# Windowed-attention kernel: Q and K products on four quarters of the array, V products on two row halves, V evicted in two operations

## The chip, the cores and the metric

The kernel runs on all 8 NeuronCores of one Trainium2 chip. Each core has five engines that run unsynchronised and meet at semaphores: TensorE (PE, with a path of its own for loading the stationary operand, PEld), VectorE (DVE), ScalarE (ACT), GpSimd (POOL) and SyncE (SP), which here only issues DMAs. The batch of 8192 images is cut into eight parts of 1024, one for each core, and the cores don't talk to each other. The metric is the device time of the slowest core, in microseconds.

## The reference, cut to what matters

Each image is 9x9 pixels of 64 channels. It is normalised in groups of two channels, projected to Q, K and V with 4 heads of 16, cut into 16 overlapping windows of 3x3 pixels, and attended within each window. The windows are summed back onto the image, and a small two-layer net with a layer norm and a GELU follows.

```
qkv = jnp.einsum('bhwc,oc->bhwo', x, w_qkv)          # x after the group norm, 64 -> 3 * 64
win = qkv[:, ri[:, None, :, None], ri[None, :, None, :], :]
q, k, v = jnp.split(win.reshape(b, 16, 9, 192), 3, axis=-1)
attn = jnp.einsum('bhwid,bhwjd->bhwij', q, k) * HEAD_DIM ** (-0.5) + bias
attn = jax.nn.softmax(attn, axis=-1)
out = jnp.einsum('bhwij,bhwjd->bhwid', attn, v)
canvas = canvas.at[:, ri[:, None, :, None], ri[None, :, None, :], :].add(tmp)   # tmp: out, by window
h1 = jnp.einsum('bhwc,oc->bhwo', canvas, w1) + b1    # 64 -> 32, then layer norm and gelu
return x + jnp.einsum('bhwc,oc->bhwo', gelu(ln(h1)), w2) + b2
```

All of it is in float32. The part that the change touches is the first line: three products with a contraction over 64 channels.

## The kernel before, in words

A core takes its 1024 images in 64 steps of 16 (`NSTEP`). A step has two halves, j = 0 and 1, of 8 images each: 4 pairs (`PAIRS`), two images to a pair. The two images of a pair lie one above the other, channels 0 to 63 of the one on partitions 0 to 63 of `xn`, the other's on partitions 64 to 127. Along the free dimension a pair has 90 columns (`GP`), so that half a step is 360 columns (`QCOLS`).

The array multiplies 128 rows by up to 128 columns. To keep two stacked images apart, the weights are laid out block by block with zeros between: `wqk_s` is 128x256 (K and Q, each 128x128 with two 64x64 blocks of zeros), `wv_s` is 128x128 with zeros likewise. `project_qk` (L712) makes two products of 360 columns for each j, K into the bank `KB` of PSUM and Q into the bank `QB`. `project_v` (L726) makes four for each j: the stationary operand is a pair's 128x90 block of `xn`, `wv_s` streams, and V of all four pairs comes to lie in the bank `VK`, which is also K's bank: V is evicted before K is written, and K before the next V.

Each float32 product shows in the profile as two records, but a transpose as one: the four products of L726 are x8 and the two of L712 are x4 for each j.

ScalarE evicts: V in one operation of 90x512 (L433, `copy_v`), K in four operations of 32 partitions each (L443, `copy_k`), which also spread the heads over a masked tile, Q in two (L422, `copy_q`), turned weights (L456), attention results (L463) and the hidden layer (L473). It also computes the exponentials (L449) and, for two steps at a time every second iteration, the GELU (L487), each with a load of its table. It issues the loads of x (L480). VectorE makes the group statistics (L569 to L591), softmax's shift and sums (L599 to L619), the sum over windows (L628), and adds the output (L653, `add_y`). GpSimd multiplies and takes powers. SyncE moves V, the weights and the attention results through memory.

Every engine has its own order, written out by hand in a function `iteration(t)`. Iteration t works on several steps at once, with lags of 1 (projection), 2 (scores), 3 (turned weights and attention), 5, 6 (hidden layer) and 8 (output). TensorE goes through four rounds r = 0 to 3 in an iteration. Round by round in the steady state, with the lines: r = 0: L761, L744 (scores, j = 0), L702 (transposes of x), L726 (V, j = 0), L798 (hidden layer, waits for the sum over windows), L775 (attention); r = 1: L761, L712 (K and Q, j = 0), L823 (output), L805 (variance), L775; r = 2: L761, L744 (j = 1), L702, L726 (V, j = 1), L775; r = 3: L761, L712 (K and Q, j = 1), L823, L812, L775.

Of the kernel's matmuls, L744 and L775 already put their outputs on 32-partition strips of PSUM, and L798 on two 64-partition halves; each takes all 128 rows of the array. L702, L712, L726, L761, L805, L812 and L823 use its whole width.

The semaphores on which the change bears are these. `project_qk` waits for `v_copied[j]` (V is evicted from the bank that K will overwrite), `q_copied[1-j]` and `x_normed[j]`. `project_v` waits for `k_copied[1-j]`. `output` writes the bank `YB` (columns 0 to 255 and 256 to 511), and `add_y` reads it and raises `y_added`.

## Time and profile before

Three runs took 1155.69, 1157.13 and 1157.73 us, a median of 1157.13 us. The profiled execution took 1154.39 us. Its slowest core, core 5, spans 1152.1 us from the first instruction to the last; the other 2.3 us lie around it. The cores span 1140.5 to 1152.1 us, and their mean granted TensorE clock is 0.987 to 0.995 of full speed.

| What | Of the span of core 5 |
|---|---|
| TensorE weight loads busy | 76%, 21790 records |
| ScalarE busy | 75%, 866.5 us |
| GpSimd busy | 77%, 886.2 us |
| L443, eviction of K | 236.2 us in 512 operations, 461 ns each |
| L712, K and Q products | 178.4 us in 512 records, 471 ns each |
| L726, V products | 136.1 us in 1024 records, 276 ns each |
| DMA queues of SyncE and ScalarE | 63.1% and 8.4% of 16 engines |

In a table of this kind busy time is a share over everything that the engine does, and says nothing of who waits for whom. Records of matmuls overlap, since the array is a pipeline: a record of L712 lasts 466 to 468 ns while the next one starts 0.3 us after it. So what a block of matmuls costs is read from the start of the block to the start of the next one in the timeline, and what it is worth from the chain of waits, which goes back from the last instruction, at each step to what released it. In the chain a block's time runs from the end of the one before it to its own end.

### The profile page before, as it was taken

What the parts mean: (1) busy time and instruction counts of PE and PEld (TensorE: products, weight loads), DVE (VectorE), ACT (ScalarE), POOL (GpSimd) and SP (SyncE); (2) the same over time, 40 slices, a digit from 0 to 9 for tenths busy, and PEclk for the clock granted to TensorE, in tenths of its full rate; (3) what the DMA queues carried; (4) which work ended last, traced back from release to release, by engine and by line L of the source; (5) the groups of instructions that cost most, each with busy time, mean ns of one, the idle gap of its engine ahead of it and who ended that gap; (6) DMA issues with size and microseconds to landing.
All of it is one profiled execution on the core that took longest, in us unless ns stands there. A gap on an engine that the chain in (4) does not pass through costs nothing.

```text
span 1152.0 us, 54421 instructions; the slowest of 8 cores (1140.5 to 1152.1 us)
## 1 busy us (share of the span) xinstructions
PE 1042.8 (91%) x21790; PEld 876.6 (76%) x21790; DVE 963.3 (84%) x2891; ACT 866.5 (75%) x1726; POOL 886.2 (77%) x1163
## 2 busy tenths in 40 slices
PE   8988988999999999999898999899999999999977
PEld 7777877777877777777777777777778777777765
DVE  6988888888889888988888888888988988888732
ACT  4877787787788887778777778778778887877730
POOL 4768778778877877887877887887787787788632
PEclk9999999999999999999999999999999999999997
DMA  3577677778778777877777877777877777786662
GB/s 83 133 178 199 177 190 202 192 193 208 204 198 203 196 195 203 204 198 188 210 178 197 209 192 183 212 197 193 211 194 194 206 203 195 194 213 181 183 165 78
DMA packets 278509, 216.96 MB, mean 188 GB/s; under 512 B 107506, under 2 KB 242162, under 8 KB 278260
## 3 DMA queue, kind: packets, MB, share of 16 engines
q1 hardware_dynamic: 193012, 192.25, 63.1%
q10 hardware_dynamic: 85248, 21.24, 8.4%
q8 instruction: 174, 2.85, 1.1%
q14 instruction: 75, 0.61, 0.2%
HBM read 93.07 MB, written 82.58 MB: 152 GB/s over the span
## 4 chain that ended last, share of the span: by engine, by line
PE 41%; DVE 21%; issue 11%; SPq 10%; ACT 8%; DMA 4%; ACTq 3%; POOL 0%; DVEq 0%
PE ps L775 7%; PE ps L761 6%; PE ps L712 6%; PE ps L744 6%; DVE prob L609 5%; PE ps L823 5%; SPq L249 4%; ACTq L480 3%; PE ps L798 3%; DMA turned<-flat 3%; DVE canvas L628 3%; SPq L259 3%; PE ps L726 3%; PE ps L805 2%; DVE top L602 2%
## 5 line engine op out<-in xcount | busy, mean ns | idle before, releaser
L355 POOL TENSOR_TENSOR wgt<-prob,total 128x144 f32<-128x144 f32 x512 | 254.0, 527 | 4.4 <-DVE total L619 4.4
L443 ACT ACTIVATE kmask<-ps 32x360 f32<-32x360 f32 x512 | 236.2, 461 | 15.7 <-PE ps L712 11.2
L775 PE MATMUL ps<-turned,vd 128*32 128x72 f32 x8192 | 198.7, 236 | 38.1 <-DMA turned<-flat 36.0
L775 PEld LDWEIGHTS ps<-turned,vd 128*32 128x32 f32 x8192 | 161.6, 147 | 63.9 <-DMA turned<-flat 44.8
L609 DVE TENSOR_TENSOR prob<-score,top 128x288 f32<-128x288 f32 x256 | 186.0, 766 | 4.4
L712 PE MATMUL ps<-xn,wqk_s 128*128 128x360 f32 x512 | 178.4, 471 | 8.4 <-ACT vnat L433 8.0
L329 POOL TENSOR_TENSOR gn_rstd<-gn_var,minus_half 128x4 f32<-128x4 f32 x128 | 129.6, 1012 | 63.8 <-DVE gn_var L586 55.1
L449 ACT ACTIVATE prob<-prob 128x576 f32<-128x576 f32 x128 | 88.0, 687 | 113.5 <-issue 66.3
L365 POOL TENSOR_TENSOR hid_sq<-hid 128x324 f32<-128x324 f32 x64 | 54.4, 850 | 151.4 <-ACT hid L473 151.4
L761 PE MATMUL ps<-cst,wgt 128*128 128x128 f32 x1024 | 168.4, 287 | 0.5 <-ACT flat L456 0.5
L422 ACT ACTIVATE qbd<-ps,cst 128x480 f32<-128x480 f32 x256 | 159.2, 677 | 3.2
L369 POOL TENSOR_TENSOR ln_rstd<-ln_var,minus_half 108x12 f32<-108x12 f32 x64 | 145.3, 2270 | 11.9 <-DVE ln_var L638 11.8
L726 PE MATMUL ps<-wv_s,xn 128*90 128x128 f32 x1024 | 136.1, 276 | 6.8 <-ACT kmask L443 5.3
L744 PE MATMUL ps<-kmask,qbd 128*30 128x60 f32 x8192 | 141.8, 222 | 0.0
L339 POOL TENSOR_TENSOR xn<-xc,gn_rstd 128x180 f32<-128x180 f32 x256 | 127.0, 517 | 17.3 <-issue 0.4
L744 PEld LDWEIGHTS ps<-kmask,qbd 128*30 128x30 f32 x8192 | 121.3, 109 | 21.8 <-issue 21.6
L599 DVE TENSOR_TENSOR score<-ps,bias_s 128x480 f32<-128x480 f32 x128 | 83.2, 650 | 62.8 <-PE ps L744 62.7
L653 DVE TENSOR_TENSOR xres<-ps,xres 108x512 f32<-108x512 f32 (+1 forms) x128 | 70.5, 551 | 71.9 <-PE ps L823 71.9
L387 POOL TENSOR_TENSOR xres<-xin,b_row 108x768 f32<-108x768 f32 x64 | 129.8, 2027 | 0.0
L726 PEld LDWEIGHTS ps<-wv_s,xn 128*90 128x90 f32 x1024 | 117.1, 160 | 12.7 <-issue 11.9
L463 ACT ACTIVATE att<-ps 128x288 f32<-128x288 f32 x256 | 104.3, 407 | 29.0 <-PE ps L775 22.1
L761 PEld LDWEIGHTS ps<-cst,wgt 128*128 128x128 f32 x1024 | 108.0, 141 | 19.7 <-issue 0.8
(52 smaller groups left out, 1809.9 us busy)
## 6 DMA issues: line engine op xcount, KB each, us to landing
turned<-flat SPq DMA_DIRECT2D x512, 72.0 KB, 3.7
o_scr<-att SPq DMA_DIRECT2D x128, 288.0 KB, 4.7
canvas<-o_scr SPq DMA_DIRECT2D x64, 576.0 KB, 5.4
vd<-v_scr SPq DMA_DIRECT2D x512, 64.0 KB, 2.8
v_scr<-vnat SPq DMA_DIRECT2D x64, 360.0 KB, 3.9
xin<-in_x ACTq DMA_DIRECT2D x192, 108.0 KB
out_y<-xres SPq DMA_DIRECT2D x64, 324.0 KB
cst<-in_consts SPq DMA_DIRECT2D x1, 131.0 KB, 2.8
```

Source lines behind the costliest of these rows:

```text
L329: nc.gpsimd.tensor_tensor(gn_rstd[:, at], gn_var[:, at], minus_half[:, 0:4], ALU.pow).then_inc(gn_rstd_ready[j], 1)
L355: ins = nc.gpsimd.tensor_tensor(view(wgt[j], 0, P, w * PAIRS * P + hh * KEYS + 2 * w, (BLOCK, 16), (5, 3), (1, 3)), view(prob[j], 0, P, hh ...
L369: nc.gpsimd.tensor_tensor(ln_rstd[0:PART, :], ln_var[0:PART, :], minus_half[0:PART, 0:PARTS * 4], ALU.pow).then_inc(ln_rstd_ready, 1)
L387: nc.gpsimd.tensor_tensor(view(xres[s % RING], 0, XROWS, 0, (C, XPARTS), (XPARTS * C, 4), (1, C)), view(xin[s % XRING], 0, XROWS, 0, (4 * ...
L422: ins = nc.scalar.activation(view(qbd[j], 0, P, h * UNIT, (8 * UNIT, 8), (2 * UNIT, 4), (1, UNIT)), view(ps, 0, P, QB, (GP // 2, 8), (10, ...
L443: ins = nc.scalar.activation(kmask[j][n * 32:n * 32 + 32, n * QCOLS:(n + 1) * QCOLS], ps[n * 32:n * 32 + 32, KB:KB + QCOLS], ACT.Copy)
L609: ins = nc.vector.tensor_tensor(view(prob[j], 0, P, w * NT, (18, 32), (3, 3), (1, 3)), view(score[j], 0, P, 2 * w, (UNIT, 32), (5, 3), (1, ...
L712: ins = nc.tensor.matmul(ps[:, to:to + QCOLS], wqk_s[:, n * P:(n + 1) * P], xn[s % 2][:, j * QCOLS:(j + 1) * QCOLS], start=True, stop=True)
L726: ins = nc.tensor.matmul(view(ps, 0, GP, VK + kk * 4 * C + rr * 4, (VREST // 2, 2 * HD), (1, 4)), xn[s % 2][:, at:at + GP], wv_s[:, :], st ...
L744: ins = nc.tensor.matmul(view(ps, 32 * a, 2 * UNIT, to, (8 * UNIT, 2), (1, 2 * UNIT)), qbd[j][:, at:at + 2 * UNIT], view(kmask[j], 0, P, k ...
L761: ins = nc.tensor.transpose(ps[:, to:to + P], wgt[r // 2][:, at:at + P], order[w])
L775: ins = nc.tensor.matmul(view(ps, 64 * e + 32 * hp, 32, OB + a * 4 * NT, (16 * NT, 2), (1, 4 * NT)), view(vd[s % VRING], 0, P, at, (VREST, ...
```

## The change

K and Q are no longer two products with 128x128 weights that are half zeros. Each becomes two products of a 64x64 block: image e's channels (array rows 64e to 64e+63) times the 64 output channels, 360 columns. Q of image e goes to the PSUM partitions 64e to 64e+63 of bank `QB`, and K of image e to the other half, 64(1-e) and up, of bank `KB`. Four products with four different pairs of row half and column half follow each other. `copy_k` reads its 32 partitions from the other half accordingly.

V is no longer four products of a 128x90 stationary block with 128 streamed columns, but eight of a 64x90 block with 64 streamed columns: image 0's on the upper row half into the bank `VK`, image 1's on the lower row half into the upper half of the bank `YB`. `copy_v` evicts the two in two operations of 90x256. Since V now shares a bank with the output, `project_v` waits for `y_added[1-j]` as well. The dummy products that keep the array busy while the pipeline fills go to `HB` instead of `YB`. The weights are stored without their zeros.

```diff
+        VB = (VK, YB + BANK // 2)
@@ copy_v
-                nc.scalar.activation(view(vnat[q], 0, GP, j * VREST // 2, (VREST, 4 * HD), (1, VREST // 2)),
-                                     view(ps, 0, GP, VK, (VREST // 2, 4 * HD), (1, VREST // 2)), ACT.Copy).then_inc(v_copied[j], 1)
+                for e in range(2):
+                    ins = nc.scalar.activation(view(vnat[q], 0, GP, j * VREST // 2 + e, (VREST, 4 * HD), (2, VREST // 4)),
+                                               view(ps, 0, GP, VB[e], (VREST // 4, 4 * HD), (1, VREST // 4)), ACT.Copy)
+                ins.then_inc(v_copied[j], 1)
@@ copy_k
-                                               ps[n * 32:n * 32 + 32, KB:KB + QCOLS], ACT.Copy)
+                                               ps[(n ^ 2) * 32:(n ^ 2) * 32 + 32, KB:KB + QCOLS], ACT.Copy)
@@ project_qk
                 for n, to in ((1, KB), (0, QB)):
-                    ins = nc.tensor.matmul(ps[:, to:to + QCOLS], wqk_s[:, n * P:(n + 1) * P],
-                                           xn[s % 2][:, j * QCOLS:(j + 1) * QCOLS], start=True, stop=True)
+                    for e in range(2):
+                        half = n ^ e
+                        ins = nc.tensor.matmul(ps[64 * half:64 * half + 64, to:to + QCOLS], wqk_s[64 * e:64 * e + 64, n * C:(n + 1) * C],
+                                               xn[s % 2][64 * e:64 * e + 64, j * QCOLS:(j + 1) * QCOLS], start=True, stop=True)
@@ project_v
                 after(pe, k_copied[1 - j], s + j)
+                after(pe, y_added[1 - j], s + 1 + j - LAG_OUT)
...
-                    ins = nc.tensor.matmul(view(ps, 0, GP, VK + kk * 4 * C + rr * 4, (VREST // 2, 2 * HD), (1, 4)),
-                                           xn[s % 2][:, at:at + GP], wv_s[:, :], start=True, stop=True)
+                    for e in range(2):
+                        rows = slice(64 * e, 64 * e + 64)
+                        ins = nc.tensor.matmul(view(ps, 0, GP, VB[e] + kk * 2 * C + rr * 2, (VREST // 4, 2 * HD), (1, 2)),
+                                               xn[s % 2][rows, at:at + GP], wv_s[rows, :], start=True, stop=True)
@@ weights on the host
-            wqk[e, :, n, e] = w[n].reshape(2, 2, HD, C).transpose(3, 1, 0, 2)
-        wv[e, :, :, :, :, e] = w[2].reshape(2, 2, HD, C).transpose(3, 1, 2, 0)
+            wqk[e, :, n] = w[n].reshape(2, 2, HD, C).transpose(3, 1, 0, 2)
+        wv[e] = w[2].reshape(2, 2, HD, C).transpose(3, 1, 2, 0)
```

Nothing changes places in any engine's order; the blocks only get more members. On TensorE, in rounds r = 2 and 3 of a steady iteration, the kernel before has this (L726 makes V, L712 makes K and Q):

```order
L761 MATMUL ps<-cst,wgt 128x128 x4
L744 MATMUL ps<-kmask,qbd 30x2x30 x32
L702 MATMUL ps<-ident,xin 128x108 x3
L726 MATMUL ps<-wv_s,xn 90x32x4 x4
L775 MATMUL ps<-turned,vd 32x2x36 x16
L761 MATMUL ps<-cst,wgt 128x128 x4
L712 MATMUL ps<-xn,wqk_s 128x360 x2
L823 MATMUL ps<-w_s,act_hid 108x256
```

In the changed kernel the same place reads as follows (its lines are 3 to 8 higher: L734 is V, L717 K and Q):

```order
L769 MATMUL ps<-cst,wgt 128x128 x4
L752 MATMUL ps<-kmask,qbd 30x2x30 x32
L705 MATMUL ps<-ident,xin 128x108 x3
L734 MATMUL ps<-wv_s,xn 90x32x2 x8
L783 MATMUL ps<-turned,vd 32x2x36 x16
L769 MATMUL ps<-cst,wgt 128x128 x4
L717 MATMUL ps<-xn,wqk_s 64x360 x4
L831 MATMUL ps<-w_s,act_hid 108x256
```

V now has eight products of half the columns, and K and Q four on 64 partitions of PSUM; the blocks around them are the same. On ScalarE, where an iteration with the GELU begins, the kernel before has:

```order
L463 ACTIVATE att<-ps 128x9x2x16
L456 ACTIVATE flat<-ps 128x288
L487 ACT_TABLE_LOAD
L487 ACTIVATE act_hid<-hid_sc,lnb,lng 128x324 x2
L433 ACTIVATE vnat<-ps 90x64x8
L473 ACTIVATE hid<-ps,b_mid 128x324
```

And the changed kernel:

```order
L466 ACTIVATE att<-ps 128x9x2x16
L459 ACTIVATE flat<-ps 128x288
L490 ACT_TABLE_LOAD
L490 ACTIVATE act_hid<-hid_sc,lnb,lng 128x324 x2
L435 ACTIVATE vnat<-ps 90x64x4 x2
L476 ACTIVATE hid<-ps,b_mid 128x324
```

The eviction of V (L433, then L435) is two operations of half the width, in the same place.

## Rows read from the trace of the kernel before

**Rows 1.** Page, part 1: busy time of each engine.

```profile
PE 1042.8 (91%) x21790; PEld 876.6 (76%) x21790; DVE 963.3 (84%) x2891; ACT 866.5 (75%) x1726; POOL 886.2 (77%) x1163
```

**Rows 2.** Chain of waits over the whole span, shares by line.

```profile
by line: issue 11.9%; PE ps L775 7.8%; PE ps L712 7.0%; PE ps L761 6.3%; DVE prob L609 5.9%; PE ps L744 5.7%; PE ps L823 4.9%; ACTq L480 3.9%; DVE canvas L628 3.8%; PE ps L798 3.3%; ACT L487 2.6%; PE ps L805 2.6%; DVE top L602 2.4%; PE ps L
```

**Rows 3.** The same chain, 580 to 634 us: start us, length us, what.

```profile
586.54 0.31 ACT flat L456
...
595.77 0.58 ACT vnat L433
...
596.48 1.45 PE ps L712 x4
...
601.72 0.67 DVE score L599
...
610.82 1.07 PE ps L798 x20
...
613.20 1.21 PE ps L712 x4
...
618.50 0.88 PE ps L726 x8
...
620.70 0.31 ACT flat L456
```

**Rows 4.** Timeline of TensorE, 599.9 to 605.2 us: start us, us busy, what.

```profile
599.90 0.65 PE L761 MATMUL ps<-cst,wgt 128*128 128x128 f32 x4
600.49 1.09 PE L744 MATMUL ps<-kmask,qbd 128*30 128x60 f32 x64
601.51 0.50 PE L702 MATMUL ps<-ident,xin 108*128 108x108 f32 x3
601.84 1.04 PE L726 MATMUL ps<-wv_s,xn 128*90 128x128 f32 x8
602.81 0.78 PE L775 MATMUL ps<-turned,vd 128*32 128x72 f32 x32
603.52 0.66 PE L761 MATMUL ps<-cst,wgt 128*128 128x128 f32 x4
604.02 1.38 PE L712 MATMUL ps<-xn,wqk_s 128*128 128x360 f32 x4
605.23 0.59 PE L823 MATMUL ps<-w_s,act_hid 128*108 128x256 f32 x2
```

**Rows 5.** The same view, 610.8 to 615.7 us.

```profile
615.11 0.64 PE L805 MATMUL ps<-cst,hid_sq 128*108 128x4 f32 x6
...
615.68 0.79 PE L775 MATMUL ps<-turned,vd 128*32 128x72 f32 x32
```

**Rows 6.** Timeline of ScalarE, 592.6 to 596.3 us, an iteration with the GELU.

```profile
592.62 0.41 ACT L463 ACTIVATE att<-ps 128x288 f32<-128x288 f32 x1
592.91 0.42 ACT L456 ACTIVATE flat<-ps 128x288 f32<-128x288 f32 x1
...
595.77 0.57 ACT L433 ACTIVATE vnat<-ps 90x512 f32<-90x512 f32 x1
596.25 0.51 ACT L473 ACTIVATE hid<-ps,b_mid 128x324 f32<-128x324 f32 x1
```

**Rows 7.** Waits over the span: us in total, times, longest us.

```profile
PE ps L798 <- DVE canvas L628: 51.0, 58, 2.0
...
PE ps L775 <- DMA turned<-flat: 24.7, 28, 5.3
...
PE ps L712 <- ACT vnat L433: 9.2, 24, 1.5
...
PE ps L726 <- ACT kmask L443: 3.6, 9, 1.0
```

**Rows 8.** Timeline, 607 to 609 us: the add that V will wait for, and V.

```profile
607.19 0.41 DVE L653 TENSOR_TENSOR xres<-ps,xres 108x256 f32<-108x256 f32 x1
...
608.96 1.08 PE L726 MATMUL ps<-wv_s,xn 128*90 128x128 f32 x8
```

More of the change, by code:

```diff
@@ L104, in build_windowed_attention @@
         minus_half = sb("minus_half", PARTS * 4)
-        wqk_s = sb("wqk_s", 2 * P)
-        wv_s = sb("wv_s", P)
+        wqk_s = sb("wqk_s", P)
+        wv_s = sb("wv_s", C)
         cst = sb("cst", consts.shape[1])
@@ L838, in iteration @@
                     j = r // 2
-                    keep_awake(FILLING, t, YB)
+                    keep_awake(FILLING, t, HB)
                     if runs(t - LAG_TURN):
@@ L868, in iteration @@
                         attend(late, (r - ATTEND) % 4)
-            keep_awake((7,), 0, YB)
+            keep_awake((7,), 0, HB)
             whole(iteration)
@@ L882 @@
     w = np.asarray(L0_conv_w_qkv).reshape(3, HEADS, HD, C)
-    wqk, wv = np.zeros((2, C, 2, 2, 2, 2, HD), f32), np.zeros((2, C, 2, HD, 2, 2), f32)
+    wqk, wv = np.zeros((2, C, 2, 2, 2, HD), f32), np.zeros((2, C, 2, HD, 2), f32)
     for e in range(2):
         for n in range(2):
-            wqk[e, :, n, e] = w[n].reshape(2, 2, HD, C).transpose(3, 1, 0, 2)
-        wv[e, :, :, :, :, e] = w[2].reshape(2, 2, HD, C).transpose(3, 1, 2, 0)
+            wqk[e, :, n] = w[n].reshape(2, 2, HD, C).transpose(3, 1, 0, 2)
+        wv[e] = w[2].reshape(2, 2, HD, C).transpose(3, 1, 2, 0)
     pos = np.asarray(L0_conv_pos_embedding)
@@ L921 @@
         "x": np.ascontiguousarray(x),
-        "wqk": wqk.reshape(P, 2 * P),
-        "wv": wv.reshape(P, P),
+        "wqk": wqk.reshape(P, P),
+        "wv": wv.reshape(P, C),
         "bias_tab": bias_tab.reshape(P, 15),
```

## The prediction

> **What bounds the kernel now.** I began with the busy shares [rows 1]. TensorE's 1042.8 us look like the bound, but four engines stand at 75 to 91% and each waits for the others, so I went on to the chain of waits. By line, K and Q (L712) have 7.0% of it [rows 2], or 0.070 x 1152.1 = 80.6 us. The reader is to see that no engine holds the chain alone: it must be followed through one period.
>
> The period is two iterations, since the GELU comes every second one: from a turned weight's eviction at 586.54 us to the same at 620.70 us, 34.2 us [rows 3]. First ScalarE runs through, from 586.54 to the end of V's eviction at 596.35 us. It releases K and Q, j = 0, at 596.48 us, and TensorE goes on to the scores. VectorE takes over at 601.72 us and holds the chain to the start of the hidden layer at 610.82 us. From there it is TensorE again, with K and Q, j = 0, at 613.20 us and V, j = 1, at 618.50 us, until 620.70 us. So of a period's four L712 blocks two are on the chain, of its four L726 blocks one, and of its four evictions of V one. With 1.45 us for an L712 that ScalarE released (24 such waits, [rows 7]) and 1.21 us for the others [rows 3], the 80.6 us are 24 x 1.45 = 34.8 us and 45.8 / 1.21 = 38 calls.
>
> **The change part by part.** K and Q: a block's x4 records start at 604.02 us and the next block at 605.23 us [rows 4], 1.21 us or 0.302 us for a record of 360 columns. That is 0.84 ns a column. The change makes x8 records of 360 columns. If they ran one by one they would take 2.42 us; what matters is how many run side by side. Before shows this for strips that differ in their columns only: the scores' 64 records of 60 columns would take 64 x 60 x 0.84 = 3.2 us alone and take 601.51 - 600.49 = 1.02 us; the attention's 32 of 72 columns would take 1.94 us and take 0.71 us [rows 4]. Both are close to four at a time. Quarters that differ in their rows don't occur. I take four at a time for them too, which leaves two rounds: 0.60 us.
>
> Against that stands the way in and out. The same x4 block of L761 takes 0.50 us up to L712 (603.52 to 604.02 us) and 0.59 us up to the scores, which are in strips (599.90 to 600.49 us) [rows 4]. So going from whole width to strips costs about 0.10 us. The first weight load of a new block can't be made ahead either: L761 at 0.50 us after the attention is 0.07 us over 4 x 128 columns x 0.84 ns = 0.43 us. I take 0.16 us for each change of layout. L712 now stands between blocks of whole width (L761 before, L823 after), so it gets two of these: 0.60 + 0.32 = 0.92 us for 1.21 us, a saving of 0.29 us. Where it waits for ScalarE the way in is hidden: now 1.45 us; then 0.60 us, 0.21 us for the pipeline and the first load (0.24 us now, with a load twice as wide) and 0.16 us for the way out, 0.97 us, a saving of about 0.47 us. On the chain: 38 x 0.29 + 24 x 0.47 = 22.3 us.
>
> The Trainium skill, TensorEngine Tiling (Array Packing), section Tiling Modes (Key Properties), says that changing the tiling mode drains the engine. By that rule each L712 pays twice, and the trace agrees that there is such a cost, 0.10 us between the two L761 blocks [rows 4]; without it L712 would save 0.61 us a call.
>
> V: 601.84 to 602.81 us is 0.97 us, of which 0.10 us is the way out into strips, which stays; 0.87 us is x8 of 128 columns [rows 4]. The change streams 64 columns at a time, 0.054 us, so the weight load of 90 columns will set the pace. The nearest row is L805, whose records stream 4 columns after a load of 108: 615.11 to 615.68 us less 0.10 us for the way out is 0.47 us for six, of which the first costs little, 0.09 us each [rows 5]; 90 / 108 of it is 0.08 us. With the two row halves side by side x16 records are 8 rounds, 0.64 us, and a new way in 0.16 us, 0.80 us in all: 0.07 us saved. V is 0.88 us of each period's chain [rows 3], some 30 times: 2 us. Bounds: 8 x 0.054 = 0.43 us, if loads hide (13 us saved), and 16 x 0.08 + 0.16 = 1.44 us, if the halves take turns (17 us lost).
>
> V's eviction: neighbouring ScalarE operations overlap. A 288-column one takes 0.41 us by itself, but the next starts after 0.29 us (592.62 to 592.91 us), and after the 512-column one after 0.48 us (595.77 to 596.25 us) [rows 6]. Two of 256 columns at 0.27 us each are 0.54 us, 0.05 us more than now. On the chain once a period directly, and once through the eviction at 586.54 us, which V's other eviction precedes: 24 x 2 x 0.05 = 2.4 us. Bounds: nothing, and 2 x 0.38 - 0.60 = 0.16 us if the two don't overlap, 8 us.
>
> V's new wait: the add that it needs ends at 607.60 us, V starts at 608.96 us [rows 8], 1.36 us later. Even a V that comes 0.3 us earlier finds it done; I cost it at nothing. If that cover went, what is queued behind V on TensorE would be late, the hidden layer (j = 0) above all, which now waits for VectorE anyway, 51.0 us in 58 times [rows 7]. K read from other partitions: the same operations at the same sizes, nothing. Smaller weights and the fill's other bank: nothing.
>
> The off-chain blocks (L712 for j = 1, V for j = 0) get shorter too, but their time goes into the waits for the window sums and for the turned weights, 51.0 and 24.7 us [rows 7].
>
> Sum: 22.3 + 2 - 2.4 = 21.9 us, from the profiled execution's 1154.4 us to 1132.5 us. The median of the runs is 2.7 us above that execution, so the forecast is 1135 us. It stands as long as nothing else takes over: VectorE has 963.3 us of work and ScalarE 866.5 us and the issue of the loads, both below it.
>
> **The rivals.** *The row halves that share a bank take turns* (slower). K of both images goes into one bank, from different row halves; Q likewise. If two row halves can't write one bank at once, K of image 0 runs alone (two records), then K of image 1 beside Q of image 0, then Q of image 1 alone: six rounds, 6 x 0.302 + 0.32 = 2.13 us for 1.21 us. That is 38 x 0.92 + 24 x 0.74 = 53 us more; with V and its eviction nearly even 1157.1 + 53 = 1210 us. It decides from (1.21 - 0.32) / 0.302 = 2.9 rounds on. For it: no row of before shows two row halves at work together. Against it: the strips, which write one bank at a time as well (the scores, all into one), come close to four at a time. The Trainium skill, in the same page's section Restrictions and Gotchas (PSUM Pressure), says that different row tiles can't access the same PSUM bank simultaneously; taken literally that is this rival. The two here write different partitions of it, and no row of before settles it.
>
> *Another chain takes over.* ScalarE is nearly without a pause from 586.54 to 596.35 us, and gets longer. If what TensorE saves in the iteration with the GELU is waited away for ScalarE, one L712 in a period keeps its saving: 38 x 0.29 - 24 x 2 x 0.05 = 8.6 us, or 3 us with evictions that don't overlap: 1149 to 1154 us. For it: L712 waits for V's eviction already, 24 times [rows 7]. Against it: those L712 stand behind the eviction, so their saving comes after ScalarE and is not waited away in that block.
>
> *The ways in and out are free*, or the loads hide: L712 saves 0.61 us each, 62 x 0.61 = 38 us, V up to 13 us: 1106 us, with other engines in the way rather 1115 us. Against it: the two L761 blocks.
>
> *The halves don't run side by side at all*, so that the change doesn't do what it says: x8 in turn is 2.74 us for 1.21 us, x16 of V 0.57 us more. At 62 x 1.5 + 30 x 0.57 = 110 us the forecast would be 1267 us, and more, since the off-chain blocks no longer fit into TensorE's 109 us of idle time [rows 1].
>
> **How the numbers follow.** Forecast 0.58; takes turns 0.10; another chain 0.17; free ways 0.10; nothing side by side 0.05. What a measurement can tell from no change is 0.2%, 2.3 us. Faster holds the forecast, the free ways and over half of the other chain: 0.78. Same: 0.05, its rest. Slower: 0.17, the two row cases and 0.02 for an unseen loss. The range leaves out the row cases and the far end of the free ways, and takes in the other chain's upper end and some loss: 1116 to 1160 us.
>
> **What would show it.** K and Q: eight records, next block 0.92 us after the first one's start, with starts in groups of four within some tens of ns; 2.1 us means turns. V: 16 records and 0.9 us to the next block. The eviction: two operations of 0.38 us, the second 0.27 us after the first. The period: 33.5 us instead of 34.2 us. The chain by line: L712's share down from 7.0% to about 5%. Wrong would be a period that doesn't shrink although the blocks do (another chain), or more idle time of TensorE before L712 on ScalarE than 9.2 us by more than a few us.

## The result, and the profile after

The change makes the kernel slower. Four runs of the changed kernel took 1170.8 to 1178.5 us, median 1172.68 us; the kernel before, on the same chips, 1154.4 to 1157.7 us, median 1156.41 us. The ratio is 1.0145, with a 95% interval of 1.0107 to 1.0183. The forecast was 1135 us and its range ended at 1160 us. The profiled execution took 1174.23 us, of which its slowest core, core 2, spans 1172.4 us.

The first look is at the cores (span, granted TensorE clock):

```profile
core 2: 1172.4 us, clock 0.960
...
core 4: 1162.4 us, clock 0.959
...
core 7: 1162.7 us, clock 0.971
```

All eight span 1161.5 to 1172.4 us, 11 to 28 us more than the same cores before, and all have a clock of 0.959 to 0.971 where before had 0.987 to 0.995. That is a thing that the prediction never spoke of.

Part 1 of the page, against [rows 1], and part 4, the chain of waits, against [rows 2]:

```profile
PE 1022.1 (87%) x23326; PEld 810.2 (69%) x23326; DVE 974.6 (83%) x2891; ACT 887.9 (76%) x1854; POOL 886.2 (76%) x1163
...
PE 39%; DVE 21%; SPq 12%; issue 10%; ACT 9%; DMA 5%; ACTq 3%; POOL 0%; DVEq 0%
PE ps L783 8%; PE ps L769 7%; PE ps L752 6%; DVE prob L612 6%; SPq L250 5%; PE ps L831 5%; DMA turned<-flat 4%; PE ps L806 4%; PE ps L717 3%; SPq L260 3%; ACTq L483 3%; DVE canvas L631 3%; PE ps L734 2%; DVE top L605 2%; PE ps L813 2%
```

The page of the kernel before has for its chain, by engine:

```profile
PE 41%; DVE 21%; issue 11%; SPq 10%; ACT 8%; DMA 4%; ACTq 3%; POOL 0%; DVEq 0%
```

TensorE's own work did get shorter: 20.7 us less busy, and K and Q (L717) have 3% of the chain where the same page before gives L712 6% (3.5% and 7.0% in the view of [rows 2]). What came in its place is SyncE's queue (SPq L250, L260: it issues the DMAs of V and of the turned weights), the wait for the turned weights (DMA turned<-flat) and a little ScalarE, which is 21.4 us busier. VectorE's share stays at 21%. The chains of all eight cores say the same more strongly: in the mean SyncE's queue goes from 59 to 122 us of the chain, VectorE from 326 to 254 us.

The blocks themselves, in TensorE's timeline, against [rows 4] and [rows 5]:

```profile
577.49 0.50 PE L705 MATMUL ps<-ident,xin 108*128 108x108 f32 x3
577.91 0.85 PE L734 MATMUL ps<-wv_s,xn 64*90 64x64 f32 x16
...
588.44 0.66 PE L769 MATMUL ps<-cst,wgt 128*128 128x128 f32 x4
589.03 0.53 PE L717 MATMUL ps<-xn,wqk_s 64*64 64x360 f32 x4
...
589.03 0.83 PE L717 MATMUL ps<-xn,wqk_s 64*64 64x360 f32 x8
589.79 1.17 PE L831 MATMUL ps<-w_s,act_hid 128*108 128x256 f32 x4
590.80 0.64 PE L813 MATMUL ps<-cst,hid_sq 128*108 128x4 f32 x6
```

The x4 row is the same view cut off at 589.20 us: by then four of the eight records had started. A record lasts 0.46 to 0.51 us, so the four run at once, and the second four behind them. Next block 0.76 us after the first start; before, 1.21 us. V has 16 records in 0.85 us, two at a time. The chain from 575 to 645 us (start, length, what), against [rows 3], shows both on the path that sets the end:

```profile
579.17 1.88 DVE prob L612 x2
...
586.72 1.07 PE ps L806 x20
...
589.10 0.76 PE ps L717 x8
589.86 1.10 PE ps L831 x4
...
595.36 2.57 DVE prob L612 x2
...
603.61 1.07 PE ps L806 x20
...
605.99 0.84 PE ps L717 x8
...
612.34 2.49 DVE prob L612 x2
...
620.52 1.07 PE ps L806 x20
...
627.97 0.79 PE ps L734 x16
...
639.91 0.64 ACT vnat L435 x2
640.68 0.83 PE ps L717 x8
```

L717 costs 0.76 to 0.84 us in the chain. But a period, from L806 at 586.72 us to L806 at 620.52 us, is 33.8 us, where 34.2 us were read before and 33.5 us were forecast; over many periods it did not shrink at all, as the count below shows. Part of the answer stands between them: the pair of subtractions L612 takes up to 2.57 us, where the chain before has

```profile
603.19 1.95 DVE prob L609 x2
```

The waits over the span, against [rows 7]:

```profile
PE ps L783 <- DMA turned<-flat: 55.2, 30, 6.7
...
ACT vnat L435 <- PE ps L734: 51.0, 40, 6.5
...
PE ps L806 <- DVE canvas L631: 42.1, 43, 2.9
...
PE ps L717 <- ACT vnat L435: 6.8, 12, 0.9
```

The wait for the sum over windows fell from 51.0 to 42.1 us and the wait for V's eviction from 9.2 to 6.8 us, 24 times to 12. The wait for the turned weights, one of the two places at which the prediction let time go without a price, rose from 24.7 to 55.2 us. What follows on such a wait is seen in TensorE's timeline from 439 us on (in brackets idle time and releaser), and in the same stretch cut into windows:

```profile
439.24 0.44 PE L820 MATMUL ps<-ident,ln_wide 108*128 108x108 f32 x3
442.30 0.80 PE L783 MATMUL ps<-turned,vd 128*32 128x72 f32 x32 [2.62 <-DMA turned<-flat]
443.03 1.12 PE L769 MATMUL ps<-cst,wgt 128*128 128x128 f32 x4
444.08 1.82 PE L752 MATMUL ps<-kmask,qbd 128*30 128x60 f32 x64
445.83 0.71 PE L705 MATMUL ps<-ident,xin 108*128 108x108 f32 x3
446.48 0.85 PE L734 MATMUL ps<-wv_s,xn 64*90 64x64 f32 x16
```

```profile
core 2: us, PE busy (x) PEld busy (x) DVE busy (x) ACT busy (x) POOL busy (x), PEclk, DMA share, GB/s
436.00:439.50 3.50, 2.94 (x51) 2.01 (x49) 3.39 (x10) 2.21 (x7) 3.50 (x6) 1.00 0.92 272
439.50:443.00 3.50, 0.88 (x34) 0.62 (x32) 2.95 (x12) 2.01 (x4) 2.96 (x4) 0.99 0.90 250
443.00:446.40 3.40, 3.40 (x79) 2.78 (x71) 2.17 (x6) 2.36 (x6) 2.04 (x4) 0.51 0.95 256
446.40:449.80 3.40, 3.40 (x78) 2.97 (x80) 3.21 (x17) 1.75 (x5) 0.73 (x1) 1.00 0.60 148
```

TensorE is busy for 0.88 of 3.50 us, and in the stretch after it the granted clock is 0.51, that is 1.2 GHz instead of 2.4. The same four L769 take 1.12 us instead of 0.66, the scores (L752) 1.82 instead of 1.09. Then the clock is back. The Trainium skill, TensorE: Matmul & The Clock Gate, Part 1 (What's actually happening), says that the array falls back to 1.2 GHz after idling; the trace agrees, 0.51 after the 2.62 us wait.

How often this happens I counted from the records of all 8 cores: steps 12 to 59 cut into pairs of iterations, each from the start of K and Q's block (j = 0) to the same block two iterations on, 192 pairs a kernel (188 in the changed one, as some starts are missing).

| Pairs of iterations | before | after |
|---|---|---|
| without a stretch at 1.2 GHz | 187, mean 33.92 us | 99, mean 33.98 us |
| with one | 5, mean 35.84 us | 89, mean 35.28 us |
| all | 33.97 us | 34.59 us |
| TensorE idle before the attention's products, a pair | 0.58 us | 1.74 us |

There are about 32 such pairs in a span. So the undisturbed pair is as long as before, where the prediction took 0.7 us off it, and all of the loss, 32 x 0.62 = 20 us, lies in pairs with a low clock. That is where the time is; whether the clock is its cause, or only stands beside it, is the question of the experiments. One thing more can be read from the traces of all eight cores: the stretches at 1.2 GHz lie in the chain of waits, 84 of 89 us a core in the changed kernel, and 73 us of these are TensorE's own work (19 us before). If TensorE takes up to twice as long there, at most (73 - 19) / 2 = 27 us of the chain are the clock's. That is an estimate of mine and a bound only, as another chain could take over.

### The profile page after: what moved, and what is told of

The parts are those of the page before. It is cut to its first block, busy times and chain, and to the rows that moved or that the text cites. A ratio compares the mean times of both kernels' runs of the same rounds, so it can differ in the third digit from the quotient of the medians.

```text
span 1172.4 us, 57621 instructions; the slowest of 8 cores (1161.5 to 1172.4 us)
## 1 busy us (share of the span) xinstructions
PE 1022.1 (87%) x23326; PEld 810.2 (69%) x23326; DVE 974.6 (83%) x2891; ACT 887.9 (76%) x1854; POOL 886.2 (76%) x1163
## 4 chain that ended last, share of the span: by engine, by line
PE 39%; DVE 21%; SPq 12%; issue 10%; ACT 9%; DMA 5%; ACTq 3%; POOL 0%; DVEq 0%
PE ps L783 8%; PE ps L769 7%; PE ps L752 6%; DVE prob L612 6%; SPq L250 5%; PE ps L831 5%; DMA turned<-flat 4%; PE ps L806 4%; PE ps L717 3%; SPq L260 3%; ACTq L483 3%; DVE canvas L631 3%; PE ps L734 2%; DVE top L605 2%; PE ps L813 2%
## 5 line engine op out<-in xcount | busy, mean ns | idle before, releaser
L783 PE MATMUL ps<-turned,vd 128*32 128x72 f32 x8192 | 206.0, 241 | 70.1 <-DMA turned<-flat 55.2
L356 POOL TENSOR_TENSOR wgt<-prob,total 128x144 f32<-128x144 f32 x512 | 254.6, 529 | 7.2 <-DVE total L622 7.2
L783 PEld LDWEIGHTS ps<-turned,vd 128*32 128x32 f32 x8192 | 167.0, 148 | 92.4 <-DMA turned<-flat 63.7
L612 DVE TENSOR_TENSOR prob<-score,top 128x288 f32<-128x288 f32 x256 | 195.8, 805 | 4.4
L769 PE MATMUL ps<-cst,wgt 128*128 128x128 f32 x1024 | 176.1, 297 | 1.7 <-issue 1.1
L370 POOL TENSOR_TENSOR ln_rstd<-ln_var,minus_half 108x12 f32<-108x12 f32 x64 | 145.3, 2271 | 19.2 <-DVE ln_var L641 18.8
L752 PE MATMUL ps<-kmask,qbd 128*30 128x60 f32 x8192 | 147.7, 226 | 3.4 <-issue 3.4
L752 PEld LDWEIGHTS ps<-kmask,qbd 128*30 128x30 f32 x8192 | 126.2, 112 | 27.3 <-issue 27.1
L656 DVE TENSOR_TENSOR xres<-ps,xres 108x512 f32<-108x512 f32 (+1 forms) x128 | 70.5, 551 | 70.6 <-PE ps L831 70.6
L769 PEld LDWEIGHTS ps<-cst,wgt 128*128 128x128 f32 x1024 | 112.9, 146 | 23.3 <-issue 5.6
L435 ACT ACTIVATE vnat<-ps 90x256 f32<-90x256 f32 x256 | 89.4, 417 | 51.4 <-PE ps L734 51.0
L831 PE MATMUL ps<-w_s,act_hid 128*108 128x256 f32 x384 | 124.4, 434 | 3.6 <-DVE xres L656 2.4
L831 PEld LDWEIGHTS ps<-w_s,act_hid 128*108 128x108 f32 x384 | 76.1, 230 | 71.4 <-issue 68.8
```

Source lines behind the costliest of these rows:

```text
L356: ins = nc.gpsimd.tensor_tensor(view(wgt[j], 0, P, w * PAIRS * P + hh * KEYS + 2 * w, (BLOCK, 16), (5, 3), (1, 3)), view(prob[j], 0, P, hh ...
L370: nc.gpsimd.tensor_tensor(ln_rstd[0:PART, :], ln_var[0:PART, :], minus_half[0:PART, 0:PARTS * 4], ALU.pow).then_inc(ln_rstd_ready, 1)
L612: ins = nc.vector.tensor_tensor(view(prob[j], 0, P, w * NT, (18, 32), (3, 3), (1, 3)), view(score[j], 0, P, 2 * w, (UNIT, 32), (5, 3), (1, ...
L752: ins = nc.tensor.matmul(view(ps, 32 * a, 2 * UNIT, to, (8 * UNIT, 2), (1, 2 * UNIT)), qbd[j][:, at:at + 2 * UNIT], view(kmask[j], 0, P, k ...
L769: ins = nc.tensor.transpose(ps[:, to:to + P], wgt[r // 2][:, at:at + P], order[w])
L783: ins = nc.tensor.matmul(view(ps, 64 * e + 32 * hp, 32, OB + a * 4 * NT, (16 * NT, 2), (1, 4 * NT)), view(vd[s % VRING], 0, P, at, (VREST, ...
```

## The experiments

Fourteen more kernels ran. "Span" and "clock" are means over all cores and timed runs, and "+" is the span's distance from the kernel before on the same chips (its mean span was 1148.1 to 1149.4 us, its clock 0.989 to 0.990). The span's mean is the finer ruler: the metric takes the slowest of eight cores, 6 to 10 us above it.

| Kernel | us, before beside it | ratio [95%] | span, + | clock |
|---|---|---|---|---|
| the change | 1172.7 / 1156.4 | 1.0145 [1.0107, 1.0183] | 1164.4, +16 | 0.966 |
| e2_v_only | 1167.3 / 1157.1 | 1.0089 [1.0062, 1.0115] | 1158.2, +8.8 | 0.981 |
| e3_qk_only | 1164.9 / 1157.1 | 1.0064 [1.0043, 1.0086] | 1155.2, +5.7 | 0.979 |
| e9_j0_quarters | 1158.0 / 1155.6 | 1.0014 [0.9996, 1.0032] | 1149.4, +0.9 | 0.986 |
| e11_split_evict | 1158.4 / 1155.6 | 1.0027 [1.0010, 1.0043] | 1151.8, +3.3 | 0.989 |
| e5_nopow_before | 1151.7 / 1156.4 | 0.9961 [0.9940, 0.9982] | 1142.4, -6.0 | 0.988 |
| e6_nopow_after | 1169.4 / 1156.4 | 1.0108 [1.0081, 1.0135] | 1157.2, +8.8 | 0.967 |
| e8_pool_before | 1155.8 / 1156.4 | 0.9978 [0.9948, 1.0008] | 1145.9, -2.5 | 0.987 |
| e7_pool_after | 1171.2 / 1156.4 | 1.0121 [1.0086, 1.0156] | 1161.6, +13.2 | 0.967 |
| e10_j0_quarters_pool | 1156.0 / 1155.6 | 1.0010 [0.9986, 1.0033] | 1145.2, -3.3 | 0.984 |
| e1_fill_2_4 | 1171.5 / 1157.1 | 1.0115 [1.0078, 1.0151] | 1163.5, +14.1 | 0.986 |
| e4_short_qk | 1162.1 / 1157.1 | 1.0047 [1.0030, 1.0064] | 1153.8, +4.4 | 0.966 |
| e12_fill_0_3 | 1170.9 / 1155.6 | 1.0129 [1.0097, 1.0160] | 1158.4, +9.9 | 0.982 |
| e13_short_qk_fill | 1161.4 / 1157.1 | 1.0042 [1.0025, 1.0058] | 1153.0, +4.8 | 0.977 |
| e14_before_fill | 1161.3 / 1157.1 | 1.0046 [1.0028, 1.0064] | 1152.9, +4.8 | 0.990 |

### The parts of the change alone

**V alone (e2) and K and Q alone (e3).** Each is the kernel before with one of the two parts of the diff: `project_v`, `copy_v` and their weights, or `project_qk`, `copy_k` and theirs.

> The changed kernel with K and Q again as two whole-width products: only V is on two row halves, in two banks, with two evictions and the new wait. Theory A: V's block is only 0.1 us shorter, idle time hardly grows: clock 0.98 to 0.99, 1154 to 1162 us. Rival (the second bank, the second eviction and the wait for the added output are what costs): 1165 to 1175 us.

> The kernel before with K and Q on the four quarters, V as before. Theory A: most of the idle time comes from here, so clock 0.96 to 0.975 and 1163 to 1173 us. Rival (V's part costs): clock 0.985 and 1140 to 1155 us.

For V alone theory A's range was missed and the rival's hit (1167.3 us); for K and Q alone theory A's time came out (1164.9 us), with a clock of 0.979, just above its range. Each part costs time by itself, 8.8 and 5.7 us of span, 14.5 together, close to the 16 us of the whole. So no meeting of the two, in the bank or in the new wait on `y_added`, is needed to explain the loss. In e3, which has no more work for any engine and less for TensorE, the time that should have been saved is gone and 5.7 us more with it.

**Quarters for j = 0 alone (e9).** Half the K and Q blocks are changed:

```diff
+                    if j == 1:
+                        ins = nc.tensor.matmul(ps[:, to:to + QCOLS], wqk_s[:, n * P:(n + 1) * P], ...)
+                        continue
```

> The kernel before with quarters only for K and Q of j = 0, the two blocks of a pair of iterations that its chain of waits goes through; K and Q of j = 1, ahead of the attention's wait for the turned weights, and all of V stay as before. Theory A (the clock falls where idle time gathers; the gain of the blocks is taken up by the held subtract and SyncE's queue): half the idle time added that the four quarters add, so clock 0.98 to 0.988, pairs at a full clock within 0.15 us of 33.85 us, time 1153 to 1161 us. Rival (the blocks on the chain do bring their 0.2 us each, and only the off-chain ones cost clock): 1140 to 1150 us.

Theory A's ranges hold: no change of time that can be measured, at a clock of 0.986, and an undisturbed pair of 33.91 us in the mean, 33.92 us before. Both L712 blocks that stand in a period's chain [rows 3] are blocks of j = 0; they are shorter now, and nothing comes of it.

**The eviction in two operations alone (e11).** The kernel before, with V's products untouched:

```diff
+                for e in range(2):
+                    ins = nc.scalar.activation(view(vnat[q], 0, GP, j * VREST // 2 + e, (VREST, 4 * HD), (2, VREST // 4)),
+                                               view(ps, 0, GP, VK + e, (VREST // 2, 4 * HD), (2, VREST // 4)), ACT.Copy)
+                ins.then_inc(v_copied[j], 1)
```

> The kernel before with V, from its one bank, evicted in two operations of 90x256. If V's two evictions are what makes the kernel with V alone on row halves slower at a full clock (34.05 against 33.85 us a pair): pairs here 33.95 to 34.1 us, time 1159 to 1165 us at an unchanged clock of 0.988. If that comes from the products on row halves: 1155 to 1159 us.

+3.3 us, with the clock of before: the term that the prediction had at 2.4 us. The undisturbed pair (34.06 us in the mean) is in the first range, the time of 1158.4 us in the second, so the expectation is met in part. The difference to e2 leaves 5.5 of its 8.8 us for V's products and their wait. Most of that lies again in pairs with a low clock, 39 in e2 and 11 here; the undisturbed pairs are 34.14 and 34.06 us.

### The loops that are nearly full

The undisturbed pair didn't shrink, so something else must hold it. In the stretch of the changed kernel's chain shown above VectorE's subtraction stands out. Its two operations of 288 columns in the timelines of VectorE and GpSimd:

```profile
578.38 0.75 DVE L605 TENSOR_REDUCE top<-score 128x64 f32<-128x576 f32 x1
579.17 1.88 DVE L612 TENSOR_TENSOR prob<-score,top 128x288 f32<-128x288 f32 x2
580.98 0.68 DVE L572 BATCH_NORM_STATS2 gn_st<-ps 128x6 f32<-128x81 f32 x4
...
578.00 0.82 POOL L377 TENSOR_TENSOR ln_wide<-ln_rstd,nought 108x384 f32<-108x384 f32 x1
578.79 1.95 POOL L356 TENSOR_TENSOR wgt<-prob,total 128x144 f32<-128x144 f32 x4
580.70 2.06 POOL L388 TENSOR_TENSOR xres<-xin,b_row 108x768 f32<-108x768 f32 x1
```

Beside GpSimd's multiplications L356 the pair takes 1.88 us; where they don't meet it takes 0.83 us (e7's timeline, below). Over the span, in the kernel before, then after, then e4 (ns, shortest, median, longest of one):

```profile
L609 DVE TENSOR_TENSOR prob<-score,top x256: 441/618/1767, 28.1 to 1092.9; 128x288 f32<-128x288 f32 x128
```

```profile
L612 DVE TENSOR_TENSOR prob<-score,top x256: 443/461/1968, 27.2 to 1112.8; 128x288 f32<-128x288 f32 x128
```

```profile
L609 DVE TENSOR_TENSOR prob<-score,top x256: 450/461/2361, 28.1 to 1100.5; 128x288 f32<-128x288 f32 x128
```

The longest goes from 1.77 to 1.97 and 2.36 us. The median falls, but the mean of one rises, 771, 805 and 869 ns. My reading, which I have not tested apart, is that the earlier the scores come, the more of the subtraction meets L355/L356. The mean of the held pairs of operations (those over 0.9 us, one in each iteration, steps 12 to 59, all cores) is 2.17 us before, 2.29 after, 2.41 in e3, 2.59 in e4. So some 0.1 to 0.4 us of what TensorE gives, in each iteration, is handed back here. The Trainium skill, SBUF — State Buffer, section SBUF: two separate sides, says that a VectorE operation with two SBUF inputs and a GpSimd operation that reads SBUF take a shared pair of ports as an exclusive lock, held for the whole instruction. These rows agree: 1.88 us against 0.83.

**GpSimd earlier (e7, e8, e10).** GpSimd multiplies the probabilities of j = 0 before its two powers instead of after them, in the changed kernel, the one before, and e9:

```diff
+                if runs(t - LAG_SCORE):
+                    weigh(t - LAG_SCORE, 0)
...
-                if runs(t - LAG_SCORE):
-                    weigh(t - LAG_SCORE, 0)
```

> The changed kernel with one change of order on GpSimd: the multiplications of softmax, j = 0, come before the power of the pixel variances and its widening, not behind them. Theory A': the subtract, j = 1, is not held by them any more or much less (below 1.5 us), and a pair of iterations gets 0.4 to 1.2 us shorter, 1130 to 1155 us; what is late instead is the layer norm's widening, and with it round 3 of TensorE. Rival (GpSimd is not in the loop): 1165 us or more.

> The kernel before with the same change of order on GpSimd. Theory A': shorter too, 1135 to 1155 us, but by less than the changed kernel gains, since TensorE's part of the loop is longer. Rival: 1155 us or more.

> The same, with GpSimd's multiplications of softmax, j = 0, ahead of the power of the pixel variances. Theory A: like the kernel before with that order, since ScalarE and SyncE's queue take over where VectorE lets go: pairs at a full clock 33.3 to 33.7 us, time 1148 to 1158 us. Rival (TensorE is what is left): 1135 to 1147 us.

Theory A' missed in e7 (1171.2 us) and just in e8 (1155.8 us), and the rival's ranges were hit; in e10 theory A was right (1156.0 us, pairs of 33.5 us in the median). In e7 the subtraction is free, as VectorE's timeline shows, and then GpSimd's:

```profile
577.42 0.83 DVE L612 TENSOR_TENSOR prob<-score,top 128x288 f32<-128x288 f32 x2
...
575.57 1.29 POOL L356 TENSOR_TENSOR wgt<-prob,total 128x144 f32<-128x144 f32 x3
576.82 2.27 POOL L370 TENSOR_TENSOR ln_rstd<-ln_var,minus_half 108x12 f32<-108x12 f32 x1
```

(L370, the power, does not hold it here.) Undisturbed pairs are 33.5 us in both e7 and e8, medians, against 33.9 and 33.8 us without the edit. The subtraction is worth 0.3 to 0.4 us a pair, but for both kernels alike: with it gone the changed kernel still isn't the faster one. e7's page says what its chain goes through then:

```profile
PE 26%; SPq 17%; ACT 16%; issue 12%; DMA 5%; ACTq 4%; DVE 2%; POOL 1%; POOLq 0%
```

SyncE's queue has 17% and ScalarE 16%. SyncE spends 80% of the steady stretch in issuing DMAs in the kernel before, 81% in the changed one and 83% in e7 (records of all cores). My theory that VectorE alone took the gain falls. Of the versions with all of their computation e8's median alone is below the kernel before, and its interval holds 1; in mean span e8 is 2.5 us below and e10, the same order with quarters for j = 0, 3.3 us below. These two spans differ by 0.8 us, no more than their spread.

**A shorter step on GpSimd (e5, e6).** The layer norm's power is replaced by a product, which leaves other numbers in its scale:

```diff
-                                        ALU.pow).then_inc(ln_rstd_ready, 1)
+                                        ALU.mult).then_inc(ln_rstd_ready, 1)
```

> The kernel before with GpSimd's power of the pixel variances (2.27 us an iteration) replaced by a multiplication of the same 12 columns (so the layer norm's scale is another). Theory A' (VectorE's subtract of softmax, j = 1, is held until GpSimd's multiplications, which follow that power, end; VectorE and GpSimd so form a loop of about 16.9 us an iteration that TensorE's savings can't shorten): the held subtract falls from 2.16 us towards 0.83 to 1.5 us, and a pair of iterations from 33.85 us by 0.5 to 1.5 us, time 1110 to 1140 us. Rival (GpSimd is not in the loop): the subtract gets shorter or not, the pair of iterations stays within 0.2 us of 33.85 us, time 1150 us or more.

> The changed kernel with the same replacement on GpSimd. Theory A': with the loop open the shorter K and Q blocks reach the time: pairs of iterations at a full clock 0.3 to 0.7 us shorter than those of the kernel before with the same replacement, and the time at or below that kernel's, minus what low clock still costs. Rival (the change costs by its changes of layout and evictions): it stays 10 to 20 us slower than that kernel.

Both gain, 6.0 and 7.2 us of span, so GpSimd has a part in what holds the period, about equally in both kernels; the distance between them stays (14.8 us). The clock stays too, 0.988 and 0.967. But theory A' asked for far more: the power falls from 2.27 to 0.22 us and GpSimd has 155 us less to do in e5, yet the held subtraction only goes from 2.17 to 2.07 us, the undisturbed pair from 33.92 to 33.69 us, and the time, 1151.7 us, is in the rival's range. In e6 theory A' is missed as well: its undisturbed pair is 33.67 us where e5's is 33.69 us, and it stays 17.7 us slower than e5, as its rival said.

### The clock

**K and Q of half the columns (e4).** The kernel before, whole width, no quarters, no split eviction; only 180 of the 360 columns of K and Q are computed:

```diff
+                cols = QCOLS if s < 1 else QCOLS // 2
```

> The kernel before, whole width throughout, but from the second step on the K and Q products stream 180 of their 360 columns (the other half of K and Q is left out), so that a block takes 0.6 us instead of 1.2 us with no change of layout. Theory A: shorter blocks alone bring the same: idle time up by 20 to 40 us, clock 0.96 to 0.975, time 1155 to 1175 us. Theories B and C: no quarters and no layout change, so the saving arrives: clock 0.985 or more, and 0.6 us on 62 calls of the chain less, about 1120 to 1125 us.

This is the run that decides most. TensorE has less to do, as in the change (993.1 us busy), and nothing else is touched. Theory A came out: the kernel gets slower, 1162.1 us and +4.4 us of span, and the clock falls to 0.966, exactly as in the changed kernel. Neither the quarters nor the change of layout is needed for that. Two blocks of a period's chain are 0.6 us shorter each, but the undisturbed pair only goes from 33.92 to 33.67 us; 109 of 192 pairs have a stretch at 1.2 GHz, and these take 34.41 us. Its timeline of TensorE and the windows around it:

```profile
590.48 1.08 PE L727 MATMUL ps<-wv_s,xn 128*90 128x128 f32 x8
593.53 1.59 PE L799 MATMUL ps<-canvas,w_bd 128*64 128x128 f32 x20 [1.97 <-DVE canvas L628]
595.05 1.20 PE L776 MATMUL ps<-turned,vd 128*32 128x72 f32 x32
```

```profile
590.40:593.80 3.40, 1.44 (x14) 1.16 (x14) 3.37 (x7) 3.37 (x6) 3.25 (x7) 0.98 0.84 223
593.80:597.20 3.40, 3.40 (x57) 3.19 (x54) 3.21 (x17) 2.31 (x5) 0.73 (x1) 0.52 0.71 179
```

Here it was VectorE's sum over windows that TensorE waited for, and in the next stretch the attention's products take 1.20 instead of 0.77 us. Time that TensorE no longer works gathers into waits at the few places where it meets the other engines, and behind a long one the clock is low.

**Dummy products (e1, e12, e13, e14).** To fill the waits, products on the identity are put before the hidden layer and before round 3's attention: 2 and 4 in e1, 0 and 3 in e12 (both the changed kernel), 3 before the attention in e13 (on e4) and in e14 (on the kernel before). The dummies write a bank that others read, so each of the four kernels also got two waits: the one shown, and one for `ln_scaled` ahead of the hidden layer.

```diff
+                        if r == 3 and 8 <= t < NSTEP:
+                            after(pe, av_copied[3], late)
+                            keep_awake((3,), 0, OB)
```

> The changed kernel, and in every steady iteration two dummy products of 128x128 before TensorE's wait for the window sums (hidden layer) and four before its wait for the turned weights in round 3 (attention). Theory A (TensorE's idle time, 64 us before and 93 us after, gathers at these two waits, and the granted clock falls to half in the stretch behind them): the mean clock comes back from 0.96 to 0.985 or more, and the time to 1150 to 1162 us. Theory B (the changes between whole width, quarters and halves are what costs): more matmuls and more changes of layout, 1172 us or above, whatever the clock does. Theory C (products on quarters lower the clock by themselves): clock stays at about 0.96, 1172 us or above.

> The changed kernel with three dummy products (0.65 us) in every steady iteration, all of them ahead of the wait for the turned weights in round 3, and none elsewhere. Theory A: most of the lost clock comes back (0.975 to 0.985), pairs at a full clock stay near 34.0 us since the dummies lie in a wait of 0.9 us an iteration: 1158 to 1166 us. Rival (idle time and clock are beside the point): 1171 us or more.

> The kernel before with K and Q products of 180 of their 360 columns (the other half left out), and three dummy products (0.65 us) an iteration ahead of the attention's wait for the turned weights in round 3. That kernel waits 2.4 us a pair of iterations there, so the dummies fit in. Theory A (low clock behind gathered idle time has a price of its own): clock from 0.966 to 0.98 or more, mean span of the cores from 5 us above that of the kernel before to within 1 us of it or below, time 1150 to 1156 us. Rival (low clock is only a sign of the late DMAs, which cost by themselves): clock up, but mean span and time as without the dummies, 1160 to 1165 us.

> The kernel before with the same three dummy products at the same place: the price of the dummies where the clock is full already. Theory A: clock unchanged at 0.99, time 2 to 8 us longer than before, since the wait there is only 0.6 us a pair of iterations. Rival (dummies are free, so that what they give in the changed kernel is all their gain): within 1 us of before.

The clock comes back: 0.986 in e1, 0.982 in e12. The time hardly does, and theory A's range of time is missed in e1 (1171.5 us), e12 (1170.9 us) and e13 (1161.4 us); only e14 came out as theory A said. e1's undisturbed pair is 34.27 us in the median (33.83 us before): the dummies stand in the chain and cost what they bring. With fewer of them, e12's mean span is 6.0 us below the changed kernel's, 1158.4 us, but the slowest core's only 3 us (1168.6 against 1171.7), and its ratio of 1.0129 is within the interval of the change. In e13 the clock rises from 0.966 to 0.977 and the span stays where it was (+4.8 us, +4.4 us without dummies), which is what the rival expected: that the low clock is only a sign of late DMAs. e14 prices the dummies, with their waits, at 4.8 us where there is nothing to win. If they cost e12 as much, or nothing at the other end, the clock between 0.966 and 0.982 is worth 6 to 11 us there, or, stretched to the whole fall from 0.989, 9 to 16 us. By the same sum e13 gives at most 4.3 us for 0.966 to 0.977, at most 9 us for the whole fall, and nothing if the dummies are free. So of the 12.7 us that the split eviction leaves of the change's 16 us the low clock can account for anything from nothing to all: these runs don't show it as the cause, and its share stays open. One reason is that it doesn't come alone. Among the changed kernel's pairs with 1.5 to 2.5 us of idle time before the attention's products, those with a low clock are 34.69 us long and those without 34.06 us; above 2.5 us the gap grows to 36.26 against 34.12. In e4 the same two groups have 34.40 against 33.74 and 34.62 against 33.74 us. So at equal idle time a pair with a low clock is longer, by 0.6 to 2.1 us, but that doesn't say which of the two came first. A late DMA costs its wait, and where the clock falls behind the wait, as it did at 443 us, the slower products come on top.

## Why the prediction was wrong

**K and Q's block.** Right in kind: eight records, in two groups of four; the next block after 0.76 us where 0.92 us was taken. Of this, 0.14 us isn't a gain. The record-to-record start of the output's first two products is 0.36 us where it was 0.22, which fits the prediction's idea that the first load of a whole-width block can't be made ahead, and in the chain L831 takes 1.10 us where L823 had 0.86 us. Block and follower together: 1.86 to 1.94 us against 1.21 + 0.86, a saving of 0.13 to 0.21 us for the 0.29 us of the sum; behind ScalarE 0.83 + 1.10 against 1.45 + 0.86, 0.38 us for 0.47 us. With these the 22.3 us would have been 14 to 17 us, so the term was too large even where every call counted. The strips called close to four at a time in fact gave 3.1 and 2.7 by the prediction's own figures; the quarters gave 2.42 / 0.76 = 3.2.

**V's block.** Right: 16 records, 0.79 us in the chain for 0.88 us (0.07 us was taken). That the block got shorter and e2 slower is again the step below.

**V's new wait, and K read from other partitions.** Right, nothing: on no core does a block of L734 wait for the add L656, and K's eviction takes 463 ns where it took 461 ns.

**V's eviction.** Right in kind, and somewhat small in size: two operations of 417 ns each in the mean (0.38 us was taken), the second 0.30 us after the first in the mean of core 2 (0.27 us was taken); e11 gives 3.3 us for 2.4 us.

**The rival that the row halves that share a bank take turns.** Refuted. Eight records of 0.302 us each are 2.42 us of streaming, done in 0.76 us; that needs both row halves at work nearly all the time, and turns over the bank would have taken six rounds, 1.8 us. The first four start within 20 ns of each other. The rule of the Trainium skill, TensorEngine Tiling (Array Packing), Restrictions and Gotchas (PSUM Pressure), that different row tiles can't access one bank at the same time, does not hold here, where the two write different partitions.

**The calls on the chain, 22.3 us.** This is the step that failed. The 62 blocks of L712 in the chain were priced as if each could be taken out. "It stands as long as nothing else takes over: VectorE has 963.3 us of work and ScalarE 866.5 us and the issue of the loads, both below it" compared busy sums, whereas the engines wait for each other in loops. The undisturbed pair stayed at 33.9 us instead of falling by 0.7. e9 shows it best: two chain blocks a period shorter, and +0.9 us; e4, with 1.2 us taken out of a period's chain, has an undisturbed pair only 0.25 us shorter. Part of it is taken up by the subtraction beside GpSimd (2.29 us an iteration where it had 2.17), but with that freed in e7 the changed kernel gained no more than the kernel before did, and its chain went through SyncE's queue and ScalarE (SPq 17%, ACT 16%). A shorter GpSimd step gave 6.0 us (e5), where no run with shorter TensorE blocks, in the order of before, gained any. Which of these loops takes up how much stays open.

**The off-chain blocks.** That "their time goes into the waits" was right for the turned weights, 24.7 to 55.2 us, and wrong for the window sums, 51.0 to 42.1 us. It was costed at nothing, and that is the second failed step, a term that the sum lacked. Long waits of TensorE are followed by stretches at 1.2 GHz, and 89 of 188 pairs have one where 5 of 192 had. The time lost beyond the missing gain lies in these pairs, and e4 shows the same from less work alone; whether the low clock or the late DMAs ahead of it make them long is not shown.

The rival *another chain takes over* was right that the saving is waited away, and that is also the sign of being wrong that came true: the blocks shrank and the period didn't. But it named ScalarE, and the wait of L717 for it fell from 9.2 to 6.8 us; it let one L712 in a period keep its saving, and none did; and its 1149 to 1154 us hold no loss. The time of 1172.7 us, outside the range, fits none of the prediction's cases but the 0.02 for a loss that it didn't see.

Accounted for: of +16 us of span, 3.3 us are the split eviction. 5.7 us come with K and Q, 5.5 us with V's products, and the remaining 1.5 us lie within the spread of the spans. Within these parts low clock and late DMAs aren't told apart. Nor was a V eviction in one operation over both banks tried.

## What to carry to other kernels

Where several engines stand at 75 to 91% and meet every few microseconds, the length of a block in the chain isn't what its shortening is worth: first shorten it artificially, as e4 does by computing half the columns, and see whether the kernel follows. If it doesn't, the time goes into waits. In this kernel long waits of TensorE, of 1.97 and 2.62 us in the two stretches shown, were followed by a stretch at half the clock, and less work took more time (e4: 1162.1 against 1157.1 us). Look at the granted clock of all cores before reading any block, and at the mean span besides the slowest core when small effects are compared.

## What was not expected of the hardware

- Four 64x64 quarters of the array run float32 products at the same time, with two row halves at one bank of PSUM on different partitions: eight records of 360 columns in 0.76 us.
- VectorE's subtraction of 288 columns takes 0.46 us alone and up to 1.97 us (2.36 us in e4) beside GpSimd's multiplications of 144 columns, but is not held by GpSimd's power of 12 columns (0.83 us a pair beside L370).
- The mean granted clock of a kernel fell from 0.989 to 0.966 when half the columns of its K and Q products were left out, and nothing else was changed (e4).
